# Attention's end: the context's maximum in pieces, output passes spread over five slots, and the rounding started behind the last weights

**Profiler page.** How to read it: one execution, slowest core, us unless ns; L and a number is a source line. 1 busy time by engine, 2 the same in 40 slices (tenths; PEclk the granted TensorE clock), 3 DMA queues, 4 the chain that set the end, 5 groups by cost and what they waited for, 6 DMA issues and landing times. The chain is left out here.

```text
span 1717.0 us, 21607 instructions
## 1 busy us (share of the span) xinstructions
PE 1410.3 (82%) x4964; PEld 666.6 (39%) x4984; DVE 1584.9 (92%) x4697; ACT 1280.1 (75%) x2808; POOL 1119.0 (65%) x1956
## 2 busy tenths in 40 slices
PE   6788889999999999999999999988684042038998
PEld 3533334444554444455444445433341022013443
DVE  4679999999999999999999999999748989999887
ACT  2328999999999999999999999999843322435664
POOL 0048999999999999999999999999730600020000
PEclk9999999999999999999999999999887575558999
DMA  7201000000001000000000000100203003000001
GB/s 257 98 25 50 1 1 1 1 1 2 24 1 50 1 1 1 25 1 19 32 1 1 1 1 1 50 1 1 80 36 154 0 19 118 0 0 7 25 30 37
DMA packets 20920, 49.56 MB, mean 29 GB/s; under 512 B 3776, under 2 KB 6336, under 8 KB 18368
## 3 DMA queue, kind: packets, MB, share of 16 engines
q1 hardware_dynamic: 16576, 45.62, 7.2%
q10 hardware_dynamic: 4224, 2.66, 0.6%
HBM read 36.72 MB, written 11.53 MB: 28 GB/s over the span
## 5 line engine op out<-in xcount | busy, mean ns | idle before, releaser
L651 POOL TENSOR_SCALAR a_pooled<-X,a_tau 128x512 f32<-128x512 f32 x768 | 518.3, 690 | 0.0
L1050 DVE BATCH_NORM_STATS2 a_state<-a_pooled 128x6 f32<-128x512 f32 x768 | 501.1, 679 | 1.0 <-POOL a_pooled L651 1.0
L745 PE MATMUL a_score_ps<-kT,xi 128*128 128x512 f32 x768 | 392.8, 616 | 29.5 <-DVE X L1041 22.7
L756 PE MATMUL a_value_ps<-a_wT,v 128*128 128x512 f32 x768 | 361.3, 609 | 0.0
L688 PE MATMUL a_turn_ps<-a_ident,X 128*128 128x128 f32 x1536 | 245.3, 285 | 51.6 <-POOL X L670 16.9
L811 ACT ACTIVATE a_summed<-X,a_ntau 128x512 f32<-128x512 f32 x384 | 274.4, 715 | 5.3 <-DVE a_ntau L970 2.1
L1046 DVE BATCH_NORM_STATS2 a_state<-a_clipped 128x6 f32<-128x512 f32 x384 | 263.2, 693 | 12.2 <-ACT a_clipped L802 12.2
L1041 DVE TENSOR_SCALAR_CACHE_REDUCE X<-a_score_ps 128x512 f32<-128x512 f32 x384 | 258.9, 674 | 9.9 <-PE a_score_ps L745 9.9
L666 POOL TENSOR_SCALAR X<-X,a_ntau 128x512 f32<-128x512 f32 x384 | 259.5, 693 | 8.5
L688 PEld LDWEIGHTS a_turn_ps<-a_ident,X 128*128 128x128 f32 x1536 | 175.7, 143 | 203.9 <-issue 74.5
L816 ACT ACTIVATE a_summed<-a_summed 128x512 f32<-128x512 f32 x384 | 239.8, 625 | 6.2
(11 more groups left out here) (200 smaller groups left out, 1849.2 us busy)
## 6 DMA issues: line engine op xcount, KB each, us to landing
raw<-in_L_ffn_W_dram SPq DMA_DIRECT2D x8, 1024.0 KB, 5.2
X<-in_x_dram SPq DMA_DIRECT2D x4, 1024.0 KB, 18.6
scratch_zT<-p_zT SPq DMA_DIRECT2D x4, 1024.0 KB, 4.5
a_zq<-scratch_zT SPq DMA_DIRECT2D x4, 1024.0 KB, 4.8
a_x<-in_x_dram SPq DMA_DIRECT2D x4, 1024.0 KB, 5.3
X<-in_ctx_dram SPq DMA_DIRECT2D x1, 4096.0 KB, 13.9
out_dram<-f_result SPq DMA_DIRECT2D x16, 256.0 KB, 2.0
scratch_x<-a_x SPq DMA_DIRECT2D x3, 1024.0 KB, 3.8
```

The costliest lines, as they stand in the source:

```text
L651: pool.tensor_scalar(pooled[:, (n + t) % POOL_RING, :], X[:, (g - j) % H, t, :], HUGE, tau[:, g % 2, j - 1, t:t + 1], ALU.min, ALU.max).th ...
L745: pe.matmul(score_ps[:, t % 2, :], xi[:, c, t * P:(t + 1) * P], kT[:, c, :], start=True, stop=True).then_inc(scores_done, 1)
L756: last = pe.matmul(value_ps[:, 0, :], v[:, n, c * HD:(c + 1) * HD], wT[:, n, :], start=n == 0, stop=n == NC - 1)
L1050: vec.bn_stats(early_stats[:, (j - 1) * QT + t, :], pooled[:, (before("pool", g) + k) % POOL_RING, :])\
```

**Old kernel.**

- median of 3 runs: 1721.37 us (1717.85 to 1722.59)
- profiled execution: 1718.88 us, span 1717.0 us
- busy share of the span: PE 82%, DVE 92%, ACT 75%, POOL 65%
- mean granted TensorE clock: 0.919
- window 1240 to 1260 us, busy us of 20: PE 11.65, DVE 8.77, ACT 17.00, POOL 7.92, clock 0.73
- window 1260 to 1280 us, busy us of 20: PE 18.89, DVE 9.38, ACT 5.46, POOL 9.32, clock 0.93
- window 1280 to 1300 us, busy us of 20: PE 18.89, DVE 12.05, ACT 14.49, POOL 0.92, clock 1.00
- window 1300 to 1320 us, busy us of 20: PE 4.99, DVE 19.53, ACT 4.00, POOL 0.50, clock 0.68

**Reference program.**

```python
def entmax15(x): ...            # thresholded square of the scores, per row
def _fp8_quant_dequant(x):      # one scale for the whole tensor
    amax = jnp.max(jnp.abs(x))
    scale = FP8_E4M3_MAX / jnp.maximum(amax, EPS)
    q = jnp.clip(x * scale, -FP8_E4M3_MAX, FP8_E4M3_MAX).astype(jnp.float8_e4m3fn)
    return q.astype(jnp.float32) / scale

# attention, 8 heads of 128, 512 memory rows, 3 steps
for _ in range(NUM_STEPS):
    scores = jnp.einsum('bhsd,hnd->bhsn', xi, K) * beta
    w = entmax15(scores)
    xi = jnp.einsum('bhsn,hnd->bhsd', w, V)
out = xi.transpose(0, 2, 1, 3).reshape(B, S, H * hd) @ Wo.T

x = x + attention(layernorm(x), memory, ...)            # x is 4 x 512 x 512
x = x + dq(layernorm(x)) @ dq(ctx_2048)                 # dq = _fp8_quant_dequant
x = x + ffn(layernorm(x), ...)
```

**Patch.** The context is loaded in four pieces, each as soon as its chain has been turned, and its maximum is taken in pieces at the ends of VectorE's slots 96, 97 and 98. The maximum over the partitions goes through two TensorE transposes around a VectorE reduction in slot 99, in place of GpSimd's all-reduce. The output passes of the last quarter are issued by head in slots 97 to 101. ScalarE scales and lifts the first pieces within slots 100 and 101, and its root of slot 99 moves ahead of the squares. VectorE's first add waits for GpSimd's last weights. The stored quarters of x1 are loaded one by one.

```diff
 CHAINS = QUARTERS * STEPS * H
+LAST = CHAINS + VALUES - 1
 PERIOD = STEPS * H
...
 OPROJ = 6
+LAST_OUTPUTS = {4: [(0, range(3)), (1, range(3))],
+                3: [(0, range(3, 4)), (1, range(3, 4))],
+                2: [(0, range(4, 5)), (1, range(4, 5))],
+                1: [(0, range(5, 6)), (1, range(5, 6))],
+                0: [(0, range(6, 7)), (1, range(6, 7)), (2, range(7)), (3, range(7))]}
+CONTEXT_MAX = {0: (0,), 1: (1,), 2: (2, 3)}
...
         self.nc, self.src, self.dst, self.grid, self.amax, self.low = nc, src, dst, grid, amax, low
-        self.lifted = sem(name + "_lifted")
+        self.gathered, self.chosen = sem(name + "_gathered"), sem(name + "_chosen")
+        self.lifted, self.part_max = sem(name + "_lifted"), sem(name + "_part_max")
         self.own_max, self.all_max = sem(name + "_own_max"), sem(name + "_all_max")
...
+    def find_part_max(self, vec, parts, c):
+        vec.tensor_reduce(parts[:, c:c + 1], self.flat(self.src, c), AX.X, ALU.max, apply_absolute_value=True)\
+            .then_inc(self.part_max, 1)
+    def join_max(self, vec, parts):
+        vec.wait_ge(self.part_max, NCH)
+        vec.tensor_reduce(self.amax[:, 0:1], parts, AX.X, ALU.max).then_inc(self.own_max, 1)
     def find_max(self, vec):
...
+    def gather_max(self, pe, bank, ident):
+        pe.wait_ge(self.own_max, 1)
+        pe.transpose(bank[0:1, 0:P], self.amax[:, 0:1], ident[:, :]).then_inc(self.gathered, 1)
+    def choose_max(self, vec, bank, row):
+        vec.wait_ge(self.gathered, 1)
+        vec.tensor_reduce(self.amax[0:1, 1:2], bank[0:1, 0:P], AX.X, ALU.max).then_inc(self.chosen, 1)
+        vec.wait_ge(self.chosen, 1)
+        vec.tensor_copy(row, self.amax[0:1, 1:2].to_broadcast([1, P])).then_inc(self.chosen, 1)
+    def spread_max(self, pe, bank, row, ident):
+        pe.wait_ge(self.chosen, 2)
+        pe.transpose(bank[:, P:P + 1], row, ident[0:1, 0:1]).then_inc(self.all_max, 1)
     def share_max(self, pool):
...
-    def find_scale(self, vec):
+    def find_scale(self, vec, largest):
         vec.wait_ge(self.all_max, 1)
-        vec.tensor_scalar(self.amax[:, 3:4], self.amax[:, 1:2], FP8_EPS, None, ALU.max).then_inc(self.chain, 1)
+        vec.tensor_scalar(self.amax[:, 3:4], largest, FP8_EPS, None, ALU.max).then_inc(self.chain, 1)
         vec.wait_ge(self.chain, 1)
...
         zmax = sb("a_zmax", [P, QT])
+        max_row = sb("a_max_row", [1, P])
         tau = sb("a_tau", [P, 2, 2, QT])
...
-            sp.wait_ge(turned, NC * (CHAINS - 4))
-            sp.dma_start(res["context"], io["ctx"].rearrange("b (k p) n -> p (b k) n", p=P)).then_inc(ctx_in, 16)
-            sp.wait_ge(turned, NC * CHAINS)
+            for c in range(NCH):
+                sp.wait_ge(turned, NC * (CHAINS - H + c + 1))
+                sp.dma_start(res["context"][:, CH * c:CH * c + CH, :],
+                             io["ctx"][c].rearrange("(k p) n -> p k n", p=P)).then_inc(ctx_in[c], 16)
             for q in range(QUARTERS - 1):
+                sp.wait_ge(turned, NC * (CHAINS - QUARTERS + q + 1))
                 sp.dma_start(res["x1"][:, QT * q:QT * q + QT, :], io["x1"][q]).then_inc(x1_in, 16)
...
             run_slots(nc.gpsimd, slot)
-            context.share_max(pool)
...
                     scores(g, trip, range(0, 2))
+                if g == LAST - 2:
+                    context.gather_max(pe, proj_ps[:, 0, :], ident)
                 if active(g, VALUES):
                     turn(g, trip, 0)
+                if g == LAST - 2:
+                    context.spread_max(pe, proj_ps[:, 0, :], max_row[0:1, :], ident)
                 if active(g, 0):
...
-                if g == CHAINS + VALUES - 3:
-                    last_output(0, range(0, 4))
-                    last_output(1, range(0, 4))
-                if g == CHAINS + VALUES - 2:
-                    last_output(2, range(0, 4))
-                if g == CHAINS + VALUES - 1:
-                    for t in range(QT - 1):
-                        last_output(t, range(4, 6))
-                    last_output(QT - 1, range(0, 6))
+                for t, heads in LAST_OUTPUTS.get(LAST - g, ()):
+                    last_output(t, heads)
...
                     pe.wait_ge(scores_taken, QT * CHAINS)
+                elif heads[0] == 0 and t == 2:
+                    pe.wait_ge(context.chain, 1)
                 elif heads[0] == 0 and t == 3:
...
             for t in range(QT):
-                last_output(t, range(6, H))
+                last_output(t, range(H - 1, H))
...
                     take_query(g - 1, trip)
+                if g == LAST - 1:
+                    late_root(g - 1, trip)
+                if g == LAST - 1:
+                    context.scale(act, 0)
+                    context.scale(act, 1)
                 if active(g, VALUES):
                     square(g, trip, 0)
+                if g == LAST - 1:
+                    context.lift(act, 0)
                 if g:
                     evacuate(g - 1, trip)
-                if EVENTS["late"](g - 1):
+                if g != LAST - 1 and EVENTS["late"](g - 1):
                     late_root(g - 1, trip)
...
                     sum_second(g, trip, 3)
+                if g == LAST - 1:
+                    context.scale(act, 2)
+                    context.lift(act, 1)
+                    context.scale(act, 3)
+                if g == LAST:
+                    context.lift(act, 2)
...
             run_slots(nc.scalar, slot)
-            evacuate(CHAINS + VALUES - 1, 0)
-            context.scale_and_lift(act)
+            evacuate(LAST, 0)
+            context.lift(act, 3)
...
             def slot(g, trip):
+                if g == LAST - 2:
+                    context.choose_max(vec, proj_ps[:, 0, :], max_row[0:1, :])
                 tail = early_program(g - 1, trip)[EARLY_HEAD:] if EVENTS["early"](g - 1) else []
...
                 small(head, len(head), early_steps)
+                for c in CONTEXT_MAX.get(g - CHAINS, ()):
+                    vec.wait_ge(ctx_in[c], 16)
+                    context.find_part_max(vec, zmax, c)
+                    if c == NCH - 1:
+                        context.join_max(vec, zmax[:, :])
+                if g == LAST - 2:
+                    context.find_scale(vec, proj_ps[:, 0, P:P + 1])
             run_slots(nc.vector, slot)
-            vec.wait_ge(ctx_in, 16)
-            context.find_max(vec)
-            context.find_scale(vec)
-            context.round_off(vec)
+            context.round_off(vec, lambda c: vec.wait_ge(weights_done, QT * CHAINS))
             vec.wait_ge(x_in, 16 * QUARTERS)
...
             tokens.find_max(vec)
-            tokens.find_scale(vec)
+            tokens.find_scale(vec, res["amax"][:, 1, 1:2])
             vec.wait_ge(tokens.scale_ready, 1)
...
         res["context"], res["x1"] = (room(res["X"][:, i:i + 4], F32, TT, D) for i in (0, 4))
-        res["ctx_in"], res["x1_in"], res["w_in"] = sem("ctx_in"), sem("x1_in"), [sem(f"w_in{i}") for i in range(3)]
+        res["ctx_in"], res["x1_in"], res["w_in"] = [sem(f"ctx_in{c}") for c in range(NCH)], sem("x1_in"), [sem(f"w_in{i}") for i in range(3)]
         prepare(nc, io, res)
```

**Predicted.** It took attention's end as a chain of engines taking turns: last weights near 1279, 20.8 us of rounding, about 1 us waiting, 2.5 us of additions. Statistics start near 1303.5 instead of 1317.6, gaining 14 us: 1707.5 us, range 1701 to 1715.

**Effect.** The kernel now needs 0.65% less time.

| | before | after |
|---|---|---|
| median | 1721.37 us | 1708.68 us (5 runs, 1707.97 to 1713.83) |
| profiled execution | 1718.88 us, span 1717.0 us | 1709.85 us, span 1707.8 us |
| mean granted TensorE clock | 0.919 | 0.923 |

The ratio is 0.9935 with a 95% interval of 0.9916 to 0.9954: the kernel is faster by 0.65%, about 11 us. The forecast time of 1707.5 us is met within 1.2 us. But one term of its sum, the price of an output pass, is half of the real one, and the maximum, which it names first among what the change removes, was hardly on the path.

The account below looks back on a forecast made before the run.

Parts of the forecast that it names:

- the price of an output pass: TensorE, behind the last values: each of the last 20 output passes was put at 0.44 us.
- the maximum, which it names first among what the change removes: VectorE, behind attention's last chain: 8.68 us removed, becoming four pieces of about 2.2 us at the ends of slots 96 to 98.
- the start of the rounding ahead of the last values: VectorE at attention's end: rounding work from 1279, with the last values only near 1292.
- The rounding: VectorE from 1279: four rounds of 4.6 us, two powers of 1.2 us, about 1 us of waiting, ending at 1301.
- The last values: TensorE at the end of attention: expected near 1292, later than before.
- the last 20 passes: TensorE, behind the last values: from 1292 at 0.44 us each, ending at 1301.
- all 7.03 us as gone from slot 99: TensorE: 7.03 us of output passes leave slot 99, where they hold up the turns of slot 100.
- The statistics: Token statistics behind attention: start near 1303.5 instead of 1317.6, after four additions of 2.5 us.
- 14: Start of the token statistics: a gain of 14 us, from 1317.6 to near 1303.5.
- both delays: Slot 99's turns wait for the maximum's last two pieces, 4.4 us; ScalarE's scales, 2 us each, stand between slot 100's squares.
- the turns of slot 99 at 6 us later: TensorE waits for the last pieces of the maximum before turning slot 99, putting that slot 6 us later.
- The way to the other side: Half-clock TensorE doubles last values and 20 passes (12 us more), slots 96 to 98 slip 3 us further: 1722 us.

**Why the time came out near the forecast, and why two of its steps missed.**

**The main cause.** The gain comes from the output passes that left slots 99 and 100. (Slots 96 to 101 are the steps in which attention's pipeline drains; a pass is one float32 matmul of the last quarter's output projection, a turn a transpose of the weights.) In the kernel before, 8 passes, 7.03 us, stood on TensorE between the values of slot 99 and the turns of slot 100. TensorE's timeline of the kernel before, with the 7.03 us of passes between its first two rows:

```profile
1259.13 5.36 PE L756 MATMUL a_value_ps<-a_wT,v 128*128 128x512 f32 x8
...
1271.20 1.04 PE L688 MATMUL a_turn_ps<-a_ident,X 128*128 128x128 f32 x8
...
1277.71 3.60 PE L729 MATMUL a_proj_ps<-woT,a_xf 128*128 128x512 f32 x8
1281.15 1.04 PE L688 MATMUL a_turn_ps<-a_ident,X 128*128 128x128 f32 x8
```

Everything behind waited for the passes: ScalarE's squares of the turned weights, the root that ScalarE issues after them, GpSimd's last weights, the last values and, behind those, ScalarE's first scale. Four more, 3.4 us, stood behind the values of slot 100. The spread leaves two in each: eight times 0.86 us, 6.9 us, less. With the passes spread and nothing else changed, the kernel took 1709.32 us, 0.9951 of the kernel before (0.9934 to 0.9968). ScalarE's evacuation of the last values came 8.2 us sooner and the token statistics started 8.1 us sooner, both counted from the start of slot 96's first clipped statistics, as all distances below. About 1 us of this is the values of slot 99, which took 4.32 us in place of 5.36; that row took 4.19 to 5.38 us in the seven traces, and 4.19, 4.91 and 5.22 us in three of them whose programs are alike up to there, so it is not shown to be the spread's doing. The whole change took 0.9935 (0.9916 to 0.9954), and the statistics started 8.2 us sooner. The maximum in pieces with the early rounding, without the spread, earned 0.13%, with 3.7 us at the marks. The two parts do not add up: on top of the spread the rest of the change moved the statistics by 0.1 us. The early root of slot 99 and the loads in pieces were not tried by themselves, but the kernel with the passes alone has neither and starts the statistics at the same place.

**The removed maximum was named as the first gain, and that step missed.** The prediction named 8.68 us of VectorE's time first among what the change removes, though its sum has no term for them. It was long and stood behind the last chain of VectorE, but TensorE and ScalarE were still at work on the last two slots. A line of VectorE's and one of ScalarE's timeline of the kernel before:

```profile
1286.87 0.15 DVE L468 TENSOR_SCALAR amax<-amax 128x1 f32<-128x1 f32 x1
```

```profile
1287.86 0.60 ACT L890 ACTIVATE a_xf<-a_value_ps 128x512 f32<-128x512 f32 x1 [2.41 <-PE a_value_ps L756]
```

The scale was known at 1287.02, and ScalarE evacuated the last values only at 1287.86. The wait that ended last was the one for the values. In the kernel with the passes alone both come together: the scale was known at 1279.30, and the evacuation ran from 1278.80 on and gave way to the first scale at 1279.34. Two runs bear this out. With the passes spread and the maximum in pieces, but ScalarE's scales and lifts behind the last evacuation, the statistics started 89.1 us behind the mark and the ratio was 0.9990; with the passes spread and the one long maximum left at the end they started at 83.8 us, and the ratio was 0.9951. So without the early rounding the maximum in pieces, with the loads and the root order that come with it, stands 5.3 us behind the one long maximum. What its move can bring is the start of the rounding ahead of the last values, and that part of the prediction was right.

**The rounding was sized rightly.** Forecast was a start behind GpSimd's last weights, near 1279, with four rounds of 4.6 us, two powers of 1.2 us and 1 us of waiting, and an end at 1301. The first add started at 1279.57 and the last round ended at 1300.61. The last values, forecast near 1292, were evacuated from 1291.88 on.

**The price of a pass was half of the real one.** The prediction divided 7.03 us by the 16 records of the row and priced the last 20 passes at 0.44 us, so that they would end at 1301 together with the rounding. The 16 records are 8 program passes: two tiles of tokens by four heads. (It also took all 7.03 us as gone from slot 99. Two passes, 1.7 us, stayed there, and two left slot 100, which it did not count.) A pass takes 0.86 us, and the 20 passes behind the last values ended at 1309.01, 8 us later than forecast. The statistics were forecast near 1303.5 and started at 1310.07. With six of the passes left out they started 5.5 us sooner, which is near six times 0.86 (5.2) and not six times 0.44 (2.6). The Trainium skill (FP8 and Floating Point Precision, TensorE Precision Notes) says that true float32 takes four passes through the array. An estimate from that page, with 512 columns at 2.4 GHz, is 4 x 0.213 = 0.85 us; the trace agrees with 0.86 us.

**Why the sum still fitted.** At the marks the change earned 7.5 us (1317.61 to 1310.07), 8.2 us when both are counted from slot 96, where the prediction said 14: little more than half. The ratio of the runs means 11 us, with an interval of 8 to 14 us. The profile has 1.7 us more behind the statistics: that stretch is 399.4 us before and 397.7 us after, though the change leaves its instructions alone. The six traces of changed kernels have 397.7 to 399.3 us there, in no order that follows the edits, so I take it for a spread of the executions. Near 200 us behind the start of the statistics 20 us of the kernel before had a granted TensorE clock of 0.50, and the same stretch of the changed kernel 0.63. The rest lies in the spread of the runs (1716.84 to 1723.38 before). So the closeness of 1707.5 to 1708.68 is largely luck: the forecast took 14 us off the median, and the medians came out 12.7 us apart though the marks moved by 8.2.

**Where the expected gain of the maximum's move went.** It made the rounding end 6.8 us sooner than in the kernel with the passes alone (74.3 against 81.1 us), and it made TensorE's line end 11.5 us later (82.6 against 71.1). These meet: both kernels start the statistics at the same place. Two causes of the delay are shown. The last two pieces of the maximum stood behind slot 98's clipped statistics, and TensorE waited 6.17 us for them before the turns of slot 99; with the pieces in VectorE's idle 3.59 us ahead of those statistics the statistics of the tokens started 4.4 us sooner. That kernel took 1705.15 us, 4.2 us less than the one with the passes alone on the same chip, so the maximum's move can pay when its pieces stand in an idle stretch. Its ratio, 0.9933 of before (0.9909 to 0.9957), does not tell it from the changed kernel's 0.9935. ScalarE's scales and lifts stood between its squares of slots 100 and 101; with them put last TensorE's line ended 6.2 us sooner (1.0 us of it in the values of slot 99, ahead of the edit), but the rounding 12.1 us later, and the kernel lost nearly all of its gain (0.9990 of before). The prediction had both delays. It put the turns of slot 99 at 6 us later; they started 7.9 us later, counted from slot 96 (33.8 against 26.0 us). Its last values near 1292 were right, so what it had wrong in TensorE's line is the passes behind them, 8 us too short. The Trainium skill (Perfetto Trace Analysis, Optimization Strategy) advises to find the gaps on the engine that one optimizes and the instruction that releases them, and to make those dependencies start sooner. By that rule the gap of 6.17 us was the one to close, and the trace agrees with the 4.4 us that closing it gave.

**The risk that did not come.** The way to the other side was a TensorE at half clock through the last values and passes. In part it came: the values of slot 100 took 5.63 us where they took 3.60 before. But the last values took 3.60 us again, and the 20 passes behind them 0.86 us each, as before the change.

**What to carry to other kernels.**

A long instruction at the end of an engine's program is worth its time only if its result is what the next step waits for last: compare the time at which it is ready with the time at which the other input is. Work that is not needed yet belongs where its engine idles, not between two steps of the drain; here eight passes, 6.9 us, moved out of two slots brought the token statistics 8 us forward, 1 us of which may be the clock's. Count the price of an operation by the program's instructions and not by the records of a row, since a float32 matmul leaves two.

**What the runs showed of the hardware.**

A float32 matmul of 128x128 by 128x512 costs 0.86 us and leaves two records in the profile: 8 of them advanced TensorE's line by 6.87 us in the kernel before (1264.33 to 1271.20), and 7 by 6.01 us in the changed one.

The granted TensorE clock over 1260 to 1280 us was 0.67 in the changed kernel, where TensorE had waited 6.17 us just ahead and waited 0.92 and 2.82 us within; the kernel before had 0.93 there, with waits of 4.02 us ahead and 1.11 us within. So part of the stretch was granted the lower level of 1.2 GHz. Slower work went with the longer waits: the eight value records of slot 100 took 5.63 us, and 3.60 us with the scales last, where the wait ahead of them was 1.11 us. But how far the clock was granted also differed between kernels that are alike up to there: the values of slot 99 took 5.22 us in the changed kernel, 4.91 with six passes left out at the very end and 4.19 with the scales last, and the granted clock of the 10 us from slot 99's turns on was 0.59, 0.62 and 0.70.

GpSimd's four additions of slot 100 took 4.71 us in the changed kernel where those of slot 99 took 2.71 us, while VectorE ran two context powers in the same stretch, the second of which took 1.58 us in place of 1.23. The lines are from the timelines of GpSimd and VectorE:

```profile
1265.01 2.71 POOL L703 TENSOR_SCALAR X<-X,a_ntau 128x512 f32<-128x512 f32 x4
...
1272.12 4.71 POOL L703 TENSOR_SCALAR X<-X,a_ntau 128x512 f32<-128x512 f32 x4
```

```profile
1272.80 1.25 DVE L515 TENSOR_SCALAR wqT<-X 128x2048 uint32<-128x2048 uint32 x1 [1.05 <-ACT X L507]
1274.69 1.58 DVE L515 TENSOR_SCALAR wqT<-X 128x2048 uint32<-128x2048 uint32 x1 [0.64 <-ACT X L507]
```

The four kernels that have the powers in this stretch all show 4.71 us; with ScalarE's scales and lifts last, and so the powers later, the additions of slot 100 took 2.69 us, and all powers 1.23 us in the kernel with the passes alone. So GpSimd and VectorE slow each other down there, unless it is ScalarE's scales, which left the stretch with the powers. By which mechanism was not tried, and it did not set the end, since VectorE idled 5.93 us later on.
